# The last row's expert bias terms in halves of 256 tokens, and its two output tiles made and stored one by one

## The chip, the core and the metric

The kernel runs on one NeuronCore of a Trainium2 chip. The metric is the device time of one launch in microseconds (us). Five engines work side by side and meet through semaphores: TensorE (PE in the profile; its weight loads are PEld) multiplies matrices into PSUM, VectorE (DVE) and ScalarE (ACT) work elementwise, GpSimd (POOL) works elementwise in SBUF, and SyncE (SP) issues DMAs.

## The reference, cut to what matters

The program is one transformer layer with adaptive layer norm: an attention part with its own MLP, then a feed-forward part with a router and low-rank experts. Four rows of 512 tokens with 256 features are computed. The change concerns the last step of the second part:

```
h = _layernorm(x) * (1 + cb) + sb
gate_base, up_base = xf @ Wg.T, xf @ Wu.T
base_out = silu(gate_base) * up_base @ Wd.T
topw, topi = top_k(softmax(xf @ Wr.T), 2)
expert_w = sum(one_hot(topi, E) * topw[..., None])
for each expert e:
    h_e = silu(gate_base + g_lora_e) * (up_base + u_lora_e)
    acc += (h_e @ Ad_e.T @ Bd_e.T * SCALING) * expert_w[:, e]
x = x + gb * (base_out + acc)
```

Each token has two experts. The 16-wide products with `Ad` of all 8 experts stand on 128 partitions. They are multiplied by a mask that holds each token's expert weight on the 16 partitions of its expert and zero elsewhere, once for the first-ranked and once for the second-ranked expert, and added. One product with the stacked `Bd` then gives both experts' term at once. "Expert bias terms" in the title means this sum and its product with `Bd`.

## The kernel before

Activations lie with the features on partitions: a tile is 128 features by 512 tokens, and a row of the batch has two such tiles (KT = 2). The kernel is written without a scheduler. Each engine has its own block of code, a helper `row_steps(row, is_last)` that is called for the four rows in turn, and the order in it is the engine's order; semaphores with counted values tie the blocks together. In rows 0 to 2 the next row's attention work is interleaved with the end of this row; in the last row nothing follows.

The last steps of a row, by engine:

- TensorE runs the feed-forward products; `down(m, v)` multiplies tile m of variant v (0 base, 1 and 2 the two ranked experts) by `wd` into PSUM banks 6 and 7, or by `ad` into bank v - 1. The last two, `down(FT - 1, 1)` and `down(FT - 1, 2)` (L1835 and L1838), signal `z_ready` once each.
- VectorE multiplies banks 0 and 1 by the masks `picks_t[2]` and `picks_t[3]` (L1367), and adds the two (L1370) into `silu_out[0]`. Each instruction signals `z_steps`, and the sum waits for the two products.
- TensorE waits for the third `z_steps` and multiplies the sum by the two halves of `bd`, 128x512 each in fp32, adding onto banks 6 and 7 (L1882). Such an fp32 product shows as two MATMUL records. The last one signals `y_ready`.
- VectorE waits for `y_ready` and forms two tiles, bank times the gate column plus the residual `h` (L1376), into `pair_tmp`, which is the same memory as `out_tiles`. The second signals `out_ready`.
- SyncE waits for `out_ready` and stores both tiles by one DMA of 512 KB (L510), signalling `stored`. Behind the last row it waits for `stored` before the program ends.

The masks (`picks_t`) are ready long before. `P` is 128, `S` 512, `B` 4.

Of the kernel before, what the change touches and what calls it, by code (L numbers as in the profile page):

```python
# [25 lines left out]
ALU = mybir.AluOpType  # L26
# [6 lines left out]
P = 128  # L33
B, S, D = 4, 512, 256
KT = D // P
# [127 lines left out]
def adaln_kernel(nc, x, smalls, wmod, wsplit, wplain, consts, masks, out):  # L163
    with ExitStack() as ctx:
# [45 lines left out]
        bank = ctx.enter_context(nc.psum_tensor("bank", [P, 8, S], F32))  # L210
# [6 lines left out]
        def plain(name):  # L217
            at, width = PLAIN[name]
            return w_plain[:, at:at + width]
# [153 lines left out]
        def out_bank(half, t):  # L373

            return bank[:, ((0, 1), (2, 5))[half][t], 0:S // 2]
# [65 lines left out]
        @block.sync  # L441
        def _(sp):
            def load_chunk(c):
                for at, to, width in chunk_runs(c):
                    sp.dma_start(stages[c][:, to:to + width], wsplit[:, at:at + width])\
                        .then_inc(chunk_loaded[c].sem, 16)

            sp.dma_start(h_next[:], x[0]).then_inc(x_loaded.sem, 16)
            sp.dma_start(small[:], smalls).then_inc(small_loaded.sem, 16)
            sp.dma_start(const[:, FIRST_CONST:], consts[:, FIRST_CONST:]).then_inc(const_loaded.sem, 16)  # L450
            wm_parts = [t.rearrange("p (k c) -> p k c", k=KT) for t in (wm, wmod)]
            front_cols, other_cols = slice(0, 2 * D), slice(2 * D, 6 * D)
            sp.dma_start(wm_parts[0][:, :, front_cols], wm_parts[1][:, :, front_cols]).then_inc(wmod_loaded[0].sem, 16)
            load_chunk(0)
            sp.dma_start(wm_parts[0][:, :, other_cols], wm_parts[1][:, :, other_cols]).then_inc(wmod_loaded[1].sem, 16)
            load_chunk(1)
            load_chunk(5)
            load_chunk(3)
            sp.dma_start(const[:, 0:FIRST_CONST], consts[:, 0:FIRST_CONST]).then_inc(trig_loaded.sem, 16)
            sp.dma_start(mask[:], masks).then_inc(mask_loaded.sem, 16)  # L460
            load_chunk(2)
            at, width = PLAIN["o"]
            for half in range(2):

# [12 lines left out]
            def stack(row, ahead):  # L477
                for i in range(3):
                    stack_tile(sp, row, i, ahead)

            def highs_back(i):

                half, is_k = i // 2, i % 2
                dest, stack_of = (k_high, k_st) if is_k else (q_high, q_st)
                for gq in range(GQ):
                    src = stack_of[0:32, half * GQ + gq, :]
                    sp.dma_start(dest[32 * gq:32 * gq + 32, half, :].bitcast(F32), src.bitcast(F32))\
                        .then_inc(high_back[i].sem, 16)

            def row_steps(row, last):  # L490
                if not last:

                    sp.wait_ge(h_moved.sem, h_moved.count(row, 1))
                    load(h_next[:], row + 1, x_loaded)

                sp.wait_ge(out_ready.sem, out_ready.count(row, 0))
                half_stacked(sp, row, 1, 0)
                sp.wait_ge(high_back[2].sem, high_back[2].count(row, GQ * 16))
                load(x_res, row, res_loaded)
                if not last:  # L500
                    stack(row, 1)

                    for half in range(2):
                        half_stacked(sp, row, half, 1)
                    sp.wait_ge(gu_ready.sem, gu_ready.count(row, FF_STEPS.index((FT - 1, 0)) + 1))
                    for i in (1, 0, 3, 2):
                        highs_back(i)

                sp.wait_ge(out_ready.sem, out_ready.count(row, 1))
                sp.dma_start(out[bass.ds(row, 1)].rearrange("b p t s -> p (b t) s"), out_tiles)\  # L510
                    .then_inc(stored.sem, 16)

            stack_tile(sp, 0, 0, 0)

            sp.wait_ge(rope_hi.sem, 2)
            stack_parts(sp, 1, (0,))
            sp.wait_ge(chunk_lo[3].sem, 1)
            sp.wait_ge(rope_hi.sem, 4)
            stack_parts(sp, 3, (0, 2), first_stacked)
            sp.wait_ge(rope_lo.sem, 4)  # L520
            stack_parts(sp, 3, (1,), first_stacked)
            sp.wait_ge(chunk_lo[2].sem, 1)
            stack_tile(sp, 0, 2, 0)
            sp.wait_ge(ones_set.sem, 1)
            sp.dma_start(k_st[MROW:KS, 4:8, :].bitcast(F32), k_st[MROW:KS, 0:4, :].bitcast(F32))\
                .then_inc(ones_back.sem, 16)
            for row in range(B):
                row_steps(row, row == B - 1)

            sp.wait_ge(stored.sem, stored.count(B - 1, 16))  # L530

        @block.gpsimd
        def _(pool):
# [441 lines left out]
        def _(dve):  # L975
# [172 lines left out]
            def row_steps(row, is_last):  # L1148
# [38 lines left out]
                for half in range(2):  # L1187
                    tokens = slice(half * S // 2, (half + 1) * S // 2)
                    for t in range(KT):
                        dve.wait_ge(o_proj.sem, o_proj.count(row, half * KT + t + 1))  # L1190
                        last = nc.vector.tensor_tensor(h[:, t, tokens], h[:, t, tokens], out_bank(half, t), ALU.add)
# [170 lines left out]

                if not is_last:
                    unit_max(row, 0, 1)
                for k in range(2):
                    dve.wait_ge(z_ready.sem, z_ready.count(row, k + 1))
                    nc.vector.tensor_tensor(silu_out[k], picks_t[2 + k], bank[:, k, :], ALU.mult)\  # L1367
                        .then_inc(z_steps.sem, 1)
                dve.wait_ge(z_steps.sem, z_steps.count(row, 2))
                nc.vector.tensor_tensor(silu_out[0], silu_out[0], silu_out[1], ALU.add).then_inc(z_steps.sem, 1)  # L1370
                if not is_last:
                    unit_max(row, 1, 1)

                dve.wait_ge(y_ready.sem, y_ready.count(row, 1))
                for t in range(KT):
                    last = nc.vector.scalar_tensor_tensor(pair_tmp[t], bank[:, 6 + t, :],  # L1376
                                                          columns(row, 5)[:, t:t + 1], h[:, t, :],
                                                          ALU.mult, ALU.add)
                last.then_inc(out_ready.sem, 1)


            head_columns()
# [34 lines left out]
        def _(pe):  # L1417
# [160 lines left out]
            def row_steps(row, is_last):  # L1578
# [75 lines left out]
                for kt, units, half in ((0, BLOCKS, 0), (0, BLOCKS, 1), (1, BLOCKS + BLOCKS // 2, 0), (1, UNITS, 1)):  # L1654
                    pe.wait_ge(ctx_done.sem, ctx_done.count(row, units))
                    for t in range(KT):
                        last = nc.tensor.matmul(out_bank(half, t), plain("o")[:, kt * D + t * P:kt * D + (t + 1) * P],
                                                ctx_n[:, kt, half * S // 2:(half + 1) * S // 2], start=kt == 0,
                                                stop=kt == KT - 1)
# [25 lines left out]
                for m in range(MT):  # L1685
# [6 lines left out]
                    if m == 0:  # L1692
                        last = first_up()
                    for part in range(2) if m else ():
                        last = normed(hi_lo("up"), 2 * INTER, slice(part * INTER + m * P, part * INTER + (m + 1) * P),
                                      bank[:, up_bank(m, part), :])
# [35 lines left out]
                for j in range(S // P):  # L1732
                    for kt in range(KT):
                        for c in range(0, P, 32):
# [3 lines left out]
                                                    start=kt == 0, stop=kt == KT - 1)  # L1738
# [138 lines left out]
                if not is_last:  # L1877
                    second_scores_for_max(row, 1)

                pe.wait_ge(z_steps.sem, z_steps.count(row, 3))  # L1880
                for t in range(KT):
                    last = nc.tensor.matmul(bank[:, 6 + t, :], plain("bd")[:, t * P:(t + 1) * P], silu_out[0],  # L1882
                                            start=False, stop=True, skip_group_check=True)
                last.then_inc(y_ready.sem, 1)

            def modulate(columns, where):

# [138 lines left out]
```

## Time and profile before

| | us |
|---|---|
| median of 3 runs | 663.03 |
| lowest and highest run | 661.91, 663.73 |
| the profiled execution's own time | 662.23 |
| its span, first to last instruction | 660.4 |
| TensorE busy in it | 620.9 |
| VectorE busy in it | 404.5 |

The times are device time of a whole launch. The profile is one execution recorded by the hardware profiler; its span is 1.8 us shorter than that execution's own time, which also holds what lies before the first and after the last instruction. In its rows each instruction has its engine and source line; an idle time of an engine is given with what ended it. Times on a timeline are us from the span's start.

### The profile page before, as it was taken

What the parts mean: (1) busy time and instruction counts of PE and PEld (TensorE: products, weight loads), DVE (VectorE), ACT (ScalarE), POOL (GpSimd) and SP (SyncE); (2) the same over time, 40 slices, a digit from 0 to 9 for tenths busy, and PEclk for the clock granted to TensorE, in tenths of its full rate; (3) what the DMA queues carried; (4) which work ended last, traced back from release to release, by engine and by line L of the source; (5) the groups of instructions that cost most, each with busy time, mean ns of one, the idle gap of its engine ahead of it and who ended that gap; (6) DMA issues with size and microseconds to landing.
All of it is one profiled execution on the core that took longest, in us unless ns stands there. A gap on an engine that the chain in (4) does not pass through costs nothing.

```text
span 660.4 us, 13983 instructions
## 1 busy us (share of the span) xinstructions
PE 620.9 (94%) x5816; PEld 424.5 (64%) x5816; DVE 404.5 (61%) x623; ACT 315.7 (48%) x478; POOL 185.2 (28%) x264
## 2 busy tenths in 40 slices
PE   5789999999999999999999999999999999969996
PEld 3545567567864667667884657766785566737783
DVE  2876644778467563668557554478647664447544
ACT  3736464356444346257443445437544435427442
POOL 1256640024016561034005662023102763000000
PEclk9989999999999999999999999999999999978999
DMA  8744000034022000025002100004202100000000
GB/s 324 243 116 130 15 2 2 1 83 110 1 59 98 5 2 2 1 49 145 1 24 72 66 1 3 1 13 117 65 0 64 66 2 3 1 1 0 1 1 32
DMA packets 16456, 31.77 MB, mean 48 GB/s; under 512 B 5060, under 2 KB 5828, under 8 KB 16260
## 3 DMA queue, kind: packets, MB, share of 16 engines
q1 hardware_dynamic: 14856, 27.98, 14.4%
q0 software_dynamic: 1152, 2.36, 1.4%
q8 instruction: 46, 0.75, 0.5%
q10 hardware_dynamic: 384, 0.52, 0.3%
q14 instruction: 18, 0.15, 0.1%
HBM read 12.99 MB, written 2.10 MB: 23 GB/s over the span
## 4 chain that ended last, share of the span: by engine, by line
PE 71%; DVE 14%; ACT 9%; issue 4%; DMA 0%; POOL 0%; DVEq 0%; SPq 0%; ACTq 0%; POOLq 0%
PE bank L1623 8%; PE bank L1533 7%; PE bank L1425 5%; PE bank L1429 5%; PE bank L1426 5%; PE bank L1710 4%; PE bank L1561 3%; PE bank L1595 3%; PE bank L1805 3%; PE bank L1569 3%; PE bank L1465 3%; PE bank L1807 3%; PE bank L1806 3%; PE bank L1831 2%; PE bank L1828 2%
## 5 line engine op out<-in xcount | busy, mean ns | idle before, releaser
L1144 DVE TENSOR_REDUCE neg_max<-bank 128x8 f32<-128x1024 f32 x64 | 77.7, 1223 | 47.8 <-PE bank L1561 47.7
L585 POOL TENSOR_SCALAR arena_r<-q_st,const 100x512 fp32r<-100x512 f32 x128 | 87.7, 702 | 48.6 <-ACT q_st L779 48.2
L1333 DVE TENSOR_TENSOR arena<-arena,bank 128x512 f32<-128x512 f32 (+1 forms) x72 | 49.5, 688 | 71.6 <-ACT arena L871 69.8
L1425 PE MATMUL bank<-n_hi,w_lo 128*128 128x512 f32 x184 | 79.5, 432 | 3.3 <-ACT n_hi L734 1.7
L1533 PE MATMUL bank<-mask 128*128 128x512 bf16 x256 | 78.9, 391 | 3.5 <-ACT n_hi L684 2.2
L871 ACT ACTIVATE arena<-bank 128x512 f32<-128x512 f32 (+1 forms) x72 | 43.1, 598 | 81.7 <-PE bank L1807 46.6
L1429 PE MATMUL bank<-n_lo,w_hi 128*128 128x512 f32 x184 | 74.1, 403 | 0.1
L808 ACT ACTIVATE tile_f<-bank 128x1024 f32<-128x1024 f32 x56 | 57.2, 1025 | 34.6 <-PE bank L1595 34.5
L1426 PE MATMUL bank<-n_hi,w_hi 128*128 128x512 f32 x184 | 73.7, 401 | 0.0
L566 POOL TENSOR_TENSOR k_wide<-n_lo,head_of 128x512 fp32r<-128x512 f32 x30 | 32.5, 1088 | 104.0 <-DMA n_lo<-k_st 104.0
L540 POOL TENSOR_TENSOR tile_f<-tile_f,const 128x512 f32<-128x512 f32 x16 | 22.3, 1395 | 118.7 <-ACT tile_f L720 118.7
L1623 PE MATMUL bank<-tile_f,v_ex 128*32 128x128 f32 x1024 | 52.5, 276 | 1.5 <-ACT tile_f L808 1.5
L1318 DVE TENSOR_TENSOR arena_r<-arena,arena_r 128x512 fp32r<-128x512 f32 (+1 forms) x72 | 51.3, 715 | 3.8 <-ACT arena_r L886 2.9
L1162 DVE RECIPROCAL arena<-bank 128x128 f32<-128x128 f32 x32 | 30.6, 957 | 37.2 <-PE bank L1623 37.2
L1595 PE MATMUL bank<-arena_r,k_st 100*128 100x512 f32 x128 | 52.9, 495 | 0.0
L779 ACT CAST q_st<-bank 4x512 fp32r<-4x512 f32 x32 | 18.5, 578 | 71.7 <-PE bank L1569 71.6
L1623 PE MATMUL bank<-tile_f,ones_ex 128*32 128x128 f32 x1024 | 51.6, 273 | 0.0
L886 ACT CAST arena_r<-arena 128x512 fp32r<-128x512 f32 (+1 forms) x72 | 44.0, 613 | 10.8 <-DVE arena L1333 3.7
L1425 PEld LDWEIGHTS bank<-n_hi,w_lo 128*128 128x128 f32 x184 | 35.2, 191 | 15.7 <-ACT n_hi L740 4.2
L1429 PEld LDWEIGHTS bank<-n_lo,w_hi 128*128 128x128 f32 x184 | 35.1, 191 | 10.4 <-DVE n_lo L1073 1.8
L1805 PE MATMUL bank<-arena_r,w_lo 128*128 128x512 f32 (+1 forms) x96 | 38.4, 400 | 2.6 <-DVE arena_r L1310 2.1
L1426 PEld LDWEIGHTS bank<-n_hi,w_hi 128*128 128x128 f32 x184 | 35.3, 192 | 8.5 <-issue 1.7
(180 smaller groups left out, 1168.8 us busy)
## 6 DMA issues: line engine op xcount, KB each, us to landing
q_st<-arena_r SPq DMA_DIRECT2D x96, 64.0 KB, 2.0
k_st<-arena_r SPq DMA_DIRECT2D x52, 64.0 KB, 2.0
k_st<-arena_r POOLq DMA_DIRECT2D x36, 64.0 KB, 2.4
h_next<-in_x SPq DMA_DIRECT2D x4, 512.0 KB, 3.6
tile_f<-in_x SPq DMA_DIRECT2D x4, 512.0 KB, 4.3
out<-arena SPq DMA_DIRECT2D x4, 512.0 KB, 2.8
n_lo<-k_st SPq DMA_DIRECT2D x24, 64.0 KB, 2.0
n_hi<-q_st SPq DMA_DIRECT2D x24, 64.0 KB, 2.0
```

Of the source, the lines that this page charges most:

```text
L585: last = nc.gpsimd.tensor_scalar(q_ex[u % 2][0:KS, :, hh, :], src, con("head")[0:KS, hh:hh + 1], 1.0, ALU.mult, ALU.mult)
L808: nc.scalar.activation(prob[a], scores, ACT.Exp, scale=SCALE).then_inc(exp_done.sem, 1)
L1144: nc.vector.tensor_reduce(neg_max[:, 2 * a:2 * a + 2, MROW:KS], slot(("s1", n)).rearrange("p a (h s) -> p a h s", s=P), AX_X, ALU.max, neg ...
L1318: nc.vector.tensor_tensor(to, pair_tmp[j % 2][0:width], ff_hl[j % 4][0][0:width].bitcast(F32), ALU.subtract)\
L1333: nc.vector.tensor_tensor(pair_tmp[n % 2][0:width], silu_out[n % 2][0:width], up, ALU.mult)\
L1425: nc.tensor.matmul(to, wl[:, at], n_hi[:, kt, :], start=kt == 0, stop=False)
L1426: nc.tensor.matmul(to, wh[:, at], n_hi[:, kt, :], start=False, stop=False)
L1429: last = nc.tensor.matmul(to, wh[:, at], n_lo[:, kt, :], start=False, stop=kt == KT - 1)
L1533: nc.tensor.matmul(to, mask[:, 0, :], mask[:, which:which + 1, :].broadcast_to([P, GH, P]), start=True, stop=False)
L1595: last = nc.tensor.matmul(to[:, g, :], k_st[0:KS, half * GQ + gq, blk * P:(blk + 1) * P], q_ex[u % 2][0:KS, gq], start=False, stop=True)
L1623: last = nc.tensor.matmul(tile, weights, prob[a][:, at:at + P], start=a == j == kind == 0, stop=a == j == 1, skip_group_check=True)
L1805: nc.tensor.matmul(to, wl[:, cols], ah, start=False, stop=False, skip_group_check=True)
```

## The change

In the last row alone, four things differ.

1. VectorE's second product (mask times bank 1) and the sum are each made in two instructions of 256 tokens, in the order product, sum, product, sum. The first product (mask times bank 0) stays whole. Each of the five signals `z_steps`.
2. TensorE multiplies each half of the sum by both halves of `bd` as soon as that half is there: four products of 256 columns instead of two of 512. In the second half each product signals `y_ready`, so that it is signalled once for each output tile.
3. VectorE waits for `y_ready` tile by tile, and each output tile signals `out_ready`.
4. SyncE stores each tile by its own DMA of 256 KB, and waits for both at the end.

The other rows keep their instructions; the only trace there is that VectorE's second output tile also names the wait for `y_ready`, at the count that the first has met.

```diff
@@ SyncE, row_steps @@
-                sp.wait_ge(out_ready.sem, out_ready.count(row, 1))
-                sp.dma_start(out[bass.ds(row, 1)].rearrange("b p t s -> p (b t) s"), out_tiles)\
-                    .then_inc(stored.sem, 16)
+                if last:
+                    for t in range(KT):
+                        sp.wait_ge(out_ready.sem, out_ready.count(row, t + 1))
+                        sp.dma_start(out[bass.ds(row, 1)].rearrange("b p t s -> p (b t) s")[:, t, :],
+                                     out_tiles[:, t, :]).then_inc(stored.sem, 16)
+                else:
...
-            sp.wait_ge(stored.sem, stored.count(B - 1, 16))
+            sp.wait_ge(stored.sem, stored.count(B - 1, KT * 16))
@@ VectorE, row_steps @@
-                for k in range(2):
-                    dve.wait_ge(z_ready.sem, z_ready.count(row, k + 1))
-                    nc.vector.tensor_tensor(silu_out[k], picks_t[2 + k], bank[:, k, :], ALU.mult)\
-                        .then_inc(z_steps.sem, 1)
-                dve.wait_ge(z_steps.sem, z_steps.count(row, 2))
-                nc.vector.tensor_tensor(silu_out[0], silu_out[0], silu_out[1], ALU.add).then_inc(z_steps.sem, 1)
+                dve.wait_ge(z_ready.sem, z_ready.count(row, 1))
+                nc.vector.tensor_tensor(silu_out[0], picks_t[2], bank[:, 0, :], ALU.mult).then_inc(z_steps.sem, 1)
+                dve.wait_ge(z_ready.sem, z_ready.count(row, 2))
+                if is_last:
+                    for half in range(2):
+                        tokens = slice(half * S // 2, (half + 1) * S // 2)
+                        nc.vector.tensor_tensor(silu_out[1][:, tokens], picks_t[3][:, tokens], bank[:, 1, tokens],
+                                                ALU.mult).then_inc(z_steps.sem, 1)
+                        dve.wait_ge(z_steps.sem, z_steps.count(row, 2 + 2 * half))
+                        nc.vector.tensor_tensor(silu_out[0][:, tokens], silu_out[0][:, tokens],
+                                                silu_out[1][:, tokens], ALU.add).then_inc(z_steps.sem, 1)
+                else:
...
-                dve.wait_ge(y_ready.sem, y_ready.count(row, 1))
                 for t in range(KT):
+                    dve.wait_ge(y_ready.sem, y_ready.count(row, t + 1 if is_last else 1))
                     last = nc.vector.scalar_tensor_tensor(pair_tmp[t], bank[:, 6 + t, :],
                                                           columns(row, 5)[:, t:t + 1], h[:, t, :],
                                                           ALU.mult, ALU.add)
-                last.then_inc(out_ready.sem, 1)
+                    if is_last or t == KT - 1:
+                        last.then_inc(out_ready.sem, 1)
@@ TensorE, row_steps @@
-                pe.wait_ge(z_steps.sem, z_steps.count(row, 3))
-                for t in range(KT):
-                    last = nc.tensor.matmul(bank[:, 6 + t, :], plain("bd")[:, t * P:(t + 1) * P], silu_out[0],
-                                            start=False, stop=True, skip_group_check=True)
-                last.then_inc(y_ready.sem, 1)
+                if is_last:
+                    for half in range(2):
+                        tokens = slice(half * S // 2, (half + 1) * S // 2)
+                        pe.wait_ge(z_steps.sem, z_steps.count(row, 3 + 2 * half))
+                        for t in range(KT):
+                            last = nc.tensor.matmul(bank[:, 6 + t, tokens], plain("bd")[:, t * P:(t + 1) * P],
+                                                    silu_out[0][:, tokens], start=False, stop=True,
+                                                    skip_group_check=True)
+                            if half:
+                                last.then_inc(y_ready.sem, 1)
+                else:
...
```

VectorE's instructions at the end of the last row, from the last lows of the feed-forward tiles (L1318) to the end, before:

```order
L1318 TENSOR_TENSOR arena_r<-arena,arena_r 64x512 [waits ff_hi] x2
L1367 TENSOR_TENSOR arena<-arena,bank 128x512 [waits z_ready] x2
L1370 TENSOR_TENSOR arena<-arena 128x512 [waits z_steps]
L1376 SCALAR_TENSOR_TENSOR arena<-bank,mod_all,h 128x512 [waits y_ready]
L1376 SCALAR_TENSOR_TENSOR arena<-bank,mod_all,h 128x512
```

and in the changed kernel, where the lines after L506 are numbered anew:

```order
L1324 TENSOR_TENSOR arena_r<-arena,arena_r 64x512 [waits ff_hi] x2
L1372 TENSOR_TENSOR arena<-arena,bank 128x512 [waits z_ready]
L1377 TENSOR_TENSOR arena<-arena,bank 128x256 [waits z_ready]
L1380 TENSOR_TENSOR arena<-arena 128x256 [waits z_steps]
L1377 TENSOR_TENSOR arena<-arena,bank 128x256
L1380 TENSOR_TENSOR arena<-arena 128x256 [waits z_steps]
L1391 SCALAR_TENSOR_TENSOR arena<-bank,mod_all,h 128x512 [waits y_ready] x2
```

Two instructions of 512 tokens have become four of 256, and the second output tile has a wait of its own. TensorE at the same place, from the last product with `ad` on, before:

```order
L1835 MATMUL bank<-arena_r,w_hi 128x512 [waits ff_hi]
L1838 MATMUL bank<-arena_r,w_lo 128x512 [waits ff_lo]
L1882 MATMUL bank<-arena,w_plain 128x512 [waits z_steps]
L1882 MATMUL bank<-arena,w_plain 128x512
L164 UNCONDITIONAL_BRANCH
```

and now:

```order
L1851 MATMUL bank<-arena_r,w_hi 128x512 [waits ff_hi]
L1854 MATMUL bank<-arena_r,w_lo 128x512 [waits ff_lo]
L1901 MATMUL bank<-arena,w_plain 128x256 [waits z_steps]
L1901 MATMUL bank<-arena,w_plain 128x256
L1901 MATMUL bank<-arena,w_plain 128x256 [waits z_steps]
L1901 MATMUL bank<-arena,w_plain 128x256
L164 UNCONDITIONAL_BRANCH
```

The two products have become four, in two groups with a wait ahead of each; nothing in front of them moved.

## Rows read from the trace of the kernel before

**Rows 1.** The head of the page, its engines, and the chain's shares by engine.
```profile
span 660.4 us, 13983 instructions
PE 620.9 (94%) x5816; PEld 424.5 (64%) x5816; DVE 404.5 (61%) x623; ACT 315.7 (48%) x478; POOL 185.2 (28%) x264
...
PE 71%; DVE 14%; ACT 9%; issue 4%; DMA 0%; POOL 0%; DVEq 0%; SPq 0%; ACTq 0%; POOLq 0%
```

**Rows 2.** The chain that ended last, its end: start us, us, what.
```profile
652.46 0.70 DVE arena L1367
653.16 0.02 issue
653.18 0.70 DVE arena L1370
653.88 0.04 issue
653.93 2.00 PE bank L1882 x4
655.93 0.02 issue
655.95 0.75 DVE arena L1376
656.70 0.66 DVEq L164
```

**Rows 3.** Timeline 652:661: start, us, engine, line, out<-in, [idle before <-releaser].
```profile
653.93 1.98 PE L1882 MATMUL bank<-arena,w_plain 128*128 128x512 f32 x4 [1.51 <-DVE arena L1370]
654.46 0.19 PEld L1882 LDWEIGHTS bank<-arena,w_plain 128*128 128x128 f32 x1 [0.24 <-issue]
654.89 0.19 PEld L1882 LDWEIGHTS bank<-arena,w_plain 128*128 128x128 f32 x1 [0.24 <-issue]
655.95 1.41 DVE L1376 SCALAR_TENSOR_TENSOR arena<-bank,mod_all,h 128x512 f32<-128x512 f32 x2 [2.08 <-PE bank L1882]
657.39 0.34 SPq L510 DMA_DIRECT2D out<-arena  x1
```

**Rows 4.** Waits of SyncE, 640:661: us in total, times, longest.
```profile
SPq L164 <- DMA out<-arena: 2.3, 1, 2.3
```

**Rows 5.** Instruction groups of VectorE by form: xcount | busy us, mean ns | idle before.
```profile
L1367 DVE TENSOR_TENSOR arena<-arena,bank 128x512 f32<-128x512 f32 x8 | 5.2, 682 | 0.1
L1370 DVE TENSOR_TENSOR arena<-arena 128x512 f32<-128x512 f32 x4 | 2.8, 692 | 0.1
L1191 DVE TENSOR_TENSOR h<-h,bank 128x256 f32<-128x256 f32 x16 | 6.5, 421 | 4.5 <-PE bank L1657 4.4
L1276 DVE TENSOR_TENSOR arena<-arena 128x256 f32<-128x256 f32 x4 | 1.7, 425 | 0.1
L1376 DVE SCALAR_TENSOR_TENSOR arena<-bank,mod_all,h 128x512 f32<-128x512 f32 x8 | 5.6, 747 | 3.0 <-PE bank L1882 3.0
```

**Rows 6.** Output projection of the last row: the chain, then the timeline.
```profile
561.52 0.78 DVE h L1191 x2
...
558.99 3.72 PE L1657 MATMUL bank<-arena,w_plain 128*128 128x256 f32 x16
```

**Rows 7.** Lines L1882 and L1657: min/median/max ns of the passes, first and last start.
```profile
L1882 PE MATMUL bank<-arena,w_plain x16: 592/592/697, 203.3 to 655.3; 128*128 128x512 f32 x16
L1657 PE MATMUL bank<-arena,w_plain x64: 379/379/483, 100.2 to 562.3; 128*128 128x256 f32 x64
```

**Rows 8.** Half-microsecond windows behind the store; last columns PEclk, DMA share, GB/s.
```profile
657.50:658.00 0.50, 0.00 (x0) 0.00 (x0) 0.00 (x0) 0.00 (x0) 0.00 (x0) 1.00 0.00 0
658.00:658.50 0.50, 0.00 (x0) 0.00 (x0) 0.00 (x0) 0.00 (x0) 0.00 (x0) 1.00 0.59 238
658.50:659.00 0.50, 0.00 (x0) 0.00 (x0) 0.00 (x0) 0.00 (x0) 0.00 (x0) 1.00 1.01 410
659.00:659.50 0.50, 0.00 (x0) 0.00 (x0) 0.00 (x0) 0.00 (x0) 0.00 (x0) 0.65 0.99 401
659.50:660.00 0.50, 0.00 (x0) 0.00 (x0) 0.00 (x0) 0.00 (x0) 0.00 (x0) 0.50 0.02 0
```

**Rows 9.** Landing of the four stores L510, then of the 64 KB copies L487.
```profile
DMA to landing us min/median/max: 2.6/2.8/3.1
...
DMA to landing us min/median/max: 1.9/2.0/2.4
```

**Rows 10.** Waits of the whole span that nothing shown explains: total, times, longest.
```profile
PEld bank L1425 <- issue: 3.6, 8, 1.9
```

**Rows 11.** Windows of one microsecond: PE, PEld, DVE, ACT, POOL busy, PEclk, DMA.
```profile
650.00:651.00 1.00, 0.70 (x3) 0.18 (x1) 0.97 (x3) 0.71 (x2) 0.00 (x0) 1.00 0.00 0
651.00:652.00 1.00, 0.93 (x3) 0.45 (x3) 0.97 (x3) 0.00 (x0) 0.00 (x0) 1.00 0.00 0
652.00:653.00 1.00, 0.42 (x1) 0.10 (x1) 0.93 (x2) 0.00 (x0) 0.00 (x0) 1.00 0.00 0
654.00:655.00 1.00, 1.00 (x3) 0.52 (x4) 0.00 (x0) 0.00 (x0) 0.00 (x0) 1.00 0.00 0
```

More of the change, by code:

```diff
@@ L507, in row_steps @@
                         highs_back(i)
-                sp.wait_ge(out_ready.sem, out_ready.count(row, 1))
-                sp.dma_start(out[bass.ds(row, 1)].rearrange("b p t s -> p (b t) s"), out_tiles)\
-                    .then_inc(stored.sem, 16)
+                if last:
[4 more added lines that the diff above has]
+                else:
+                    sp.wait_ge(out_ready.sem, out_ready.count(row, 1))
+                    sp.dma_start(out[bass.ds(row, 1)].rearrange("b p t s -> p (b t) s"), out_tiles)\
+                        .then_inc(stored.sem, 16)
             stack_tile(sp, 0, 0, 0)
@@ L1364, in row_steps @@
                     unit_max(row, 0, 1)
-                for k in range(2):
-                    dve.wait_ge(z_ready.sem, z_ready.count(row, k + 1))
-                    nc.vector.tensor_tensor(silu_out[k], picks_t[2 + k], bank[:, k, :], ALU.mult)\
-                        .then_inc(z_steps.sem, 1)
-                dve.wait_ge(z_steps.sem, z_steps.count(row, 2))
-                nc.vector.tensor_tensor(silu_out[0], silu_out[0], silu_out[1], ALU.add).then_inc(z_steps.sem, 1)
+                dve.wait_ge(z_ready.sem, z_ready.count(row, 1))
[10 more added lines that the diff above has]
+                else:
+                    nc.vector.tensor_tensor(silu_out[1], picks_t[3], bank[:, 1, :], ALU.mult).then_inc(z_steps.sem, 1)
+                    dve.wait_ge(z_steps.sem, z_steps.count(row, 2))
+                    nc.vector.tensor_tensor(silu_out[0], silu_out[0], silu_out[1], ALU.add).then_inc(z_steps.sem, 1)
                 if not is_last:
                     unit_max(row, 1, 1)
-                dve.wait_ge(y_ready.sem, y_ready.count(row, 1))
                 for t in range(KT):
+                    dve.wait_ge(y_ready.sem, y_ready.count(row, t + 1 if is_last else 1))
                     last = nc.vector.scalar_tensor_tensor(pair_tmp[t], bank[:, 6 + t, :],
@@ L1878, in row_steps @@
                     second_scores_for_max(row, 1)
-                pe.wait_ge(z_steps.sem, z_steps.count(row, 3))
-                for t in range(KT):
-                    last = nc.tensor.matmul(bank[:, 6 + t, :], plain("bd")[:, t * P:(t + 1) * P], silu_out[0],
-                                            start=False, stop=True, skip_group_check=True)
-                last.then_inc(y_ready.sem, 1)
+                if is_last:
[9 more added lines that the diff above has]
+                else:
+                    pe.wait_ge(z_steps.sem, z_steps.count(row, 3))
+                    for t in range(KT):
+                        last = nc.tensor.matmul(bank[:, 6 + t, :], plain("bd")[:, t * P:(t + 1) * P], silu_out[0],
+                                                start=False, stop=True, skip_group_check=True)
+                    last.then_inc(y_ready.sem, 1)
             def modulate(columns, where):
```

## Prediction

> **What bounds the kernel now.** I read the head of the page first, then the chain of work that ended last, then the last nine microseconds of the timeline, since the diff's computing branches are taken in the last row of the batch alone. Over the whole span the kernel is bound by TensorE: it is busy for 620.9 of 660.4 us and holds 71% of the chain [rows 1]. The end is another case. From 652.46 us the chain leaves dense TensorE work and becomes a relay in which one engine works at a time [rows 2, 3]: VectorE multiplies (0.70) and adds (0.70), TensorE multiplies by `bd` (2.00), VectorE forms two output tiles (0.75, the second ending at 655.95 + 1.41 = 657.36), SyncE issues one store at 657.39. The profile's chain stops in VectorE's own drain at that point; the wait table shows what really holds the end, SyncE's 2.3 us wait for the store [rows 4]. That wait starts at 657.39 + 0.34 = 657.73, so the data is confirmed at about 660.03, and the closing handshake takes the other 0.37 us to 660.4. So the tail from 652.46 is 7.94 us long, 1.2% of the span, and nothing overlaps in it. The change can win only there.
>
> **Halves on VectorE.** The second product and the sum, 0.68 and 0.69 us for 128x512, become two of each over 256 tokens. An elementwise instruction of the same kind on 128x256 takes 421 ns with a PSUM input and 425 ns from SBUF [rows 5]. A half therefore costs more than half, by about 0.08 us each, and VectorE is 0.32 us busier for the four. The first instruction starts when the second product's bank is complete, at 652.46 as before: product of half 0 to 652.88, 0.02 for the handover, sum of half 0 to 653.33. The handover to TensorE takes 0.05 (653.88 to 653.93 before [rows 2]), so TensorE starts at 653.38 instead of 653.93. The product of half 1 waits for nothing that is late: it follows the sum's start by about 0.39 (two of the 128x256 form took 0.78 in the chain [rows 6]), starts at 653.29 and ends at 653.71; its sum ends at 654.16, and half 1 can start on TensorE at 654.21.
>
> The Trainium skill speaks against this part: "VectorE: DVE Perf Modes", section "Rules for kernel authors", advises fewer operations rather than fewer semaphores in a chain of dependent ones. By that rule alone the split would lose its 0.32 us; the rows agree that each instruction carries a fixed part, but only 0.16 us of it comes before TensorE's new start, against 0.55 us of earlier start.
>
> **Halves on TensorE.** Each fp32 product shows as two passes. In the 128x512 form four passes took 1.98 us, the last one 0.592 long, so one follows the other by 0.46, or by 0.43 once the first has paid 0.10 for its weights (the loads start at 653.93, 654.46 and 654.89) [rows 3, 7]. The output projection uses the same form with 256 columns: 16 passes in 3.72 us with a last one of 0.379, so (3.72 - 0.379)/15 = 0.223 each [rows 6, 7]. That is the row nearest to the new instructions, and I take it: half the columns cost half the time, although the weights are loaded twice (0.19 each, within 0.223). Half 0 holds TensorE from 653.38 to 653.38 + 0.10 + 4 x 0.223 = 654.37. Half 1 was ready at 654.21, so it follows without a gap, with 0.16 us to spare. If that cover is gone the loss is small, since the next two steps have slack of their own: tile 0 is complete at 654.37 + 0.22 + 0.38 = 654.97, tile 1 at 655.42, against 655.91 for both before.
>
> **Tiles one by one.** VectorE starts tile 0 at 655.01 instead of 655.95. Two such instructions took 1.41 with 0.746 for one [rows 3, 5], so the second starts 0.66 after the first, at 655.67; tile 1 has been there since 655.42, so its new wait is already met. It ends at 656.42 against 657.36. **Gain on the computing side: 0.94 us.** Of this the early wait for tile 0 alone would bring 0.66 (tile 1 would then wait for the 655.91 of before, and end at 656.70), and the halves bring 0.28.
>
> **Stores one by one.** Of the old store's 2.64 us from issue to landing, the 16 DMA engines were busy for 0.5 x (0.59 + 1.01 + 0.99) = 1.30 us, from about 658.2 to 659.5 [rows 8]: 0.8 us pass before the data moves and 0.53 after. The last store is now half as large, 256 KB, and its data takes 0.65. Tile 0's store is issued at 655.79, its data moves from 656.6 to 657.25; tile 1's is issued at 656.45, after the 0.35 us that SyncE needs for the first, its data moves from 657.25 to 657.9 and is confirmed at 658.42. The two transfers just fit behind one another. **Gain: another 0.65 us.** The bounds of this term come from two kinds of row: at worst the smaller store lands no sooner than the whole one (2.6 to 3.1 us over the four stores), gain 0; at best it lands like a 64 KB copy, 1.9 to 2.0 us, gain 0.75 [rows 8, 9]. I take 0.65, since it comes from the busy time of this very transfer.
>
> **Costed at nothing.** In the other three rows the second tile's instruction gains a wait on a count that it has already met, and TensorE and VectorE have attention work around it; even 0.08 us each (the overlap of two such instructions, 0.746 - 0.66) would be hidden under the other rows' TensorE work. The larger final count of SyncE costs nothing by itself. No instruction crosses a queue's boundary, and no transfer of another kind runs in the tail.
>
> **The sum.** 0.94 + 0.65 = 1.59 us, all on the path. The profiled execution took 662.23 us for a span of 660.4; it becomes 660.6 for a span of 658.8. It lies 0.8 below the median of 663.03, which I carry over: 663.03 - 1.6 = **661.4 us**, 0.24% less. A measurement of this kernel can tell about 0.3%, or 1.99 us, from no change; the three runs of before alone spread over 1.8 us.
>
> **Rivals.**
> *The store doesn't shrink.* Halving a tile's rows in HBM from 4 KB to 2 KB could cost the transfers what their size saves. For it: no such pair of stores is in the trace. Against it: the old store moved at 401 to 410 GB/s, an even stream that shows no large cost per store [rows 8]. Then 0.94 remains: 662.1 us. The Trainium skill bears on this, in "DMA: Bandwidth & Descriptors", section "Bandwidth": it asks for large transfers and lists 0.95 us for 64 KB and 6.15 us for 1 MB of engine time. By the line between these two, an estimate, two stores of 256 KB would take 0.6 us longer than one of 512 KB and the change would gain about 1.0; but by the same line one of 512 KB takes 3.4 us, where the trace has 1.30. Chance 0.10.
>
> *A stall eats the gain.* The program has waits that nothing in the profile explains; the longest on TensorE's weight queue is 1.9 us [rows 10]. Two more matmuls and some waits shift the code in the tail. One such wait there would end the run at 661.4 + 1.9 = 663.3 us. Against it: the tail of before has only waits of 0.24 of this kind [rows 3]. Chance 0.04.
>
> *The clock falls in the tail: slower.* TensorE's granted clock is 1.00, its level of 2.4 GHz, through all of the relay, with gaps of up to 1.5 us, and falls to 0.50, that is 1.2 GHz, only from about 659.2, some 3 us after the last matmul [rows 3, 8, 11]. If it fell at 650, where TensorE's work has thinned out, its work from there on would take twice as long: 0.70 + 0.93 + 0.42 = 2.05 us in the three stretches up to 653 [rows 11] and some 2.0 in the halves. With all of it on the path 4.05 us are added and 1.6 taken off: 663.03 - 1.6 + 4.05 = 665.5 us. It decides only if the clock falls before half 0 starts at 653.4, which costs the 2.0; a fall between the halves costs 4 x 0.223 = 0.9 and leaves a gain of 0.7. Against it: the gap in front of the last products gets shorter, 0.95 us instead of 1.5. Chance 0.03.
>
> *The change does less than it says:* half 1 waits for the whole of half 0 on VectorE and TensorE, and the output tiles are still made after both. Then only the store's 0.65 and some tenths remain, 662.2. The order of the instructions speaks against it. Chance 0.03.
>
> **How the numbers follow.** The forecast has 0.80. Within it the true gain lies between 1.2 and 1.8 (bounds above), and the spread of two medians, some 0.7 us, is laid over it. That puts about 0.3 of the forecast's weight beyond 1.99, and it is where all of "faster" comes from: 0.26. The clock rival and a little of the stall rival give slower by over 0.3%: 0.04. The rest, 0.70, is within 0.3%. The range reaches down to a gain of 1.8 with 1.0 of spread, 660.2, and up to the rival in which the store does not shrink (662.1) with 0.7 of spread, 662.8.
>
> **What would show it right or wrong.** TensorE's first 128x256 product should start about 0.95 us after the last pass of the product with `ad`, where it was 1.5 (652.43 to 653.93); eight passes of about 0.22 should follow without a gap. VectorE's first output tile should start before TensorE's last pass ends, and the second 0.66 after the first. Two stores 0.66 apart, the DMA engines busy for 1.3 us in one piece, and the end 3.01 - 0.65 = 2.4 us after the last store's issue. It is wrong if there is a gap between the halves, if the DMA engines are busy for clearly more than 1.3 us in total, or if the clock in the relay is below 1.00.

## The result and the profile after

The changed kernel took 660.77 us in the median of 19 runs, the kernel before 662.91 us in 19 runs beside it. The ratio is 0.9967 with a 95% interval of 0.9956 to 0.9979: 2.1 us less, between 1.4 and 2.9. Run again with the experiments (e2) it gave 0.9971 (0.9955 to 0.9986).

The profile does not show this where I looked for it. The head of the changed kernel's page:

```profile
span 657.7 us, 13994 instructions
PE 620.8 (94%) x5820; PEld 425.9 (65%) x5820; DVE 404.7 (62%) x625; ACT 316.0 (48%) x478; POOL 185.2 (28%) x264
```

Four matmul records and two VectorE instructions more than in [rows 1], and a span 2.7 us shorter. The chain's end, to be laid beside [rows 2]:

```profile
649.29 0.44 PE bank L1854
649.73 0.02 issue
649.75 0.43 DVE arena L1377
650.18 0.02 issue
650.21 0.43 DVE arena L1380
650.64 0.04 issue
650.68 3.79 PE bank L1901 x8
654.48 0.02 issue
654.50 0.75 DVE arena L1391
```

I call the stretch from the end of the last pass with `ad` to the end of the span the relay. Before it took 660.4 - 652.43 = 7.97 us. Here it starts at 649.73 and takes 657.7 - 649.73 = 7.97 us as well. The halves of VectorE are as predicted, 0.43 each, and TensorE starts 0.95 us after the last pass with `ad` instead of 1.50. But the eight half passes with `bd` take 3.79 us, where 0.10 + 7 x 0.223 + 0.38 = 2.04 was expected, and the whole 2.7 us stand in front of the relay, in code that the change does not touch. The windows say why the passes are slow (columns as in [rows 11], the clock third from the end):

```profile
649.00:650.00 1.00, 0.71 (x2) 0.19 (x1) 0.92 (x2) 0.00 (x0) 0.00 (x0) 0.94 0.00 0
650.00:650.50 0.50, 0.00 (x0) 0.00 (x0) 0.47 (x2) 0.00 (x0) 0.00 (x0) 0.50 0.00 0
651.00:651.50 0.50, 0.50 (x2) 0.41 (x2) 0.42 (x1) 0.00 (x0) 0.00 (x0) 0.50 0.00 0
654.00:655.00 1.00, 0.46 (x2) 0.00 (x0) 0.90 (x2) 0.00 (x0) 0.00 (x0) 0.50 0.00 0
```

The granted clock fell from 1.00 to 0.50, from 2.4 to 1.2 GHz, at about 649.9 us, before the products with `bd`. In [rows 8, 11] it fell only behind all of TensorE's work. SyncE's side is as forecast: two stores in

```profile
654.43 1.20 SPq L512 DMA_DIRECT2D out<-arena  x2
```

each 0.34 long, so the second was issued at 655.29, and the span ends 2.41 us later, where it was 3.01 (657.39 to 660.4 [rows 3]).

So there were two open questions: is the change worth anything when the clock is equal, and do the 2.7 us in front belong to it?

### The profile page after: what moved, and what is told of

It reads as the page before. It is cut to its first block, busy times and chain, and to the rows that moved or that the text cites. A ratio compares the mean times of both kernels' runs of the same rounds, so it can differ in the third digit from the quotient of the medians.

```text
span 657.7 us, 13994 instructions
## 1 busy us (share of the span) xinstructions
PE 620.8 (94%) x5820; PEld 425.9 (65%) x5820; DVE 404.7 (62%) x625; ACT 316.0 (48%) x478; POOL 185.2 (28%) x264
## 4 chain that ended last, share of the span: by engine, by line
PE 73%; DVE 14%; ACT 9%; issue 4%; DMA 1%; SPq 0%; DVEq 0%; ACTq 0%
PE bank L1639 8%; PE bank L1549 7%; PE bank L1441 5%; PE bank L1442 5%; PE bank L1445 5%; PE bank L1726 4%; PE bank L1577 3%; PE bank L1611 3%; PE bank L1821 3%; PE bank L1585 3%; PE bank L1481 3%; PE bank L1823 3%; PE bank L1822 3%; PE bank L1847 2%; PE bank L1844 2%
## 5 line engine op out<-in xcount | busy, mean ns | idle before, releaser
L1549 PE MATMUL bank<-mask 128*128 128x512 bf16 x256 | 77.8, 386 | 3.4 <-ACT n_hi L690 2.2
```

The costliest lines, as they stand in the source:

```text
L1549: nc.tensor.matmul(to, mask[:, 0, :], mask[:, which:which + 1, :].broadcast_to([P, GH, P]), start=True, stop=False)
```

## The experiments

Three theories were on the table. A: the change saves 1.6 us in the relay, and where the clock falls differs between executions. B: the changed kernel itself makes the clock fall. C: the earlier start of the relay belongs to the change. A fourth, D, came up after the first four runs: gaps in TensorE's work bring the falls, and filling them holds the clock.

### e1 and e2: both kernels again

No edit.

> The kernel before, unchanged, for a second profile. The relay is measured from the end of the last pass with `ad` to the end of the span; in the first profile it was 660.4 - 652.43 = 7.97 us. Theory A (the clock's place in the tail is a matter of the single execution, and the change saves 1.6 us at the full clock): if the granted clock is 1.00 in the product with `bd`, 7.95 to 8.0 us again; if it is 0.50 there, the 1.98 us of the product doubles and the relay takes about 9.8. Theory B (the changed kernel itself makes the clock fall): the clock is 1.00 here. Theory C (the 2.7 us by which the changed kernel's profile reached the relay earlier belong to the change): the last pass with `ad` ends at 652.4 within 0.5 us again; under A it may end 2 us earlier or later.

> The changed kernel, unchanged, for a second profile. In the first one the relay took 657.7 - 649.73 = 7.97 us with the clock at 0.50 in all eight half passes. Theory A: with the clock at 1.00 the relay takes 6.4 us, at 0.50 8.0 us, and which of the two it is changes from profile to profile. Theory B: the clock is 0.50 again and the relay 8.0 us. Theory C: the last pass with `ad` ends at 649.7 within 0.5 us again.

e1 took 1.0005 (0.9991 to 1.002) of the time of before. Its profile, the kernel before for the second time, has the chain

```profile
651.43 0.45 PE bank L1838
651.87 0.02 issue
651.90 0.70 DVE arena L1367
652.60 0.02 issue
652.62 0.70 DVE arena L1370
653.32 0.04 issue
653.36 3.79 PE bank L1882 x4
657.16 0.03 issue
657.18 0.75 DVE arena L1376
```

and a span of 661.7 us. The product with `bd` takes 3.79 us instead of the 2.00 of [rows 2], and the clock has already fallen ahead of it:

```profile
652.00:653.00 1.00, 0.00 (x0) 0.00 (x0) 0.97 (x2) 0.00 (x0) 0.00 (x0) 0.63 0.00 0
```

The relay is 661.7 - 651.88 = 9.8 us, as A says. So the kernel before has the fall too, and B is out: my first profile of it was one that happened to be spared. e2 reached the relay at 650.35 and ended at 658.4, with the clock at 0.50 again: 8.05 us. At the low clock the change saves 9.8 - 8.0 = 1.8 us.

### e3, e4, e5: the parts one by one

e3 makes products and sum whole again and keeps the single tiles and stores:

```diff
 # VectorE, and likewise TensorE
-                if is_last:
+                if False:
                     for half in range(2):
 # TensorE, whole products
-                    last.then_inc(y_ready.sem, 1)
+                        if is_last or t == KT - 1:
+                            last.then_inc(y_ready.sem, 1)
```

> The change without its halves: product, sum and the products with `bd` stay whole, the output tiles and the stores go one by one. At the full clock tile 0 is complete after two passes, 1.1 us after TensorE starts, so its forming starts 0.86 us earlier than before, but tile 1 waits for the last pass: the second tile ends 0.66 us earlier, the smaller last store brings 0.65. Relay 7.97 - 1.31 = 6.66 us under my terms; if the store brings nothing 7.3; with the clock at 0.50 some 1.8 us more in either case, 8.5. Time against before: -1.3 us.

e4 keeps the halves alone:

```diff
-                    dve.wait_ge(y_ready.sem, y_ready.count(row, t + 1 if is_last else 1))
+                    dve.wait_ge(y_ready.sem, y_ready.count(row, KT if is_last else 1))
-                    if is_last or t == KT - 1:
+                    if t == KT - 1:
                         last.then_inc(out_ready.sem, 1)
 # SyncE: one store, and a final wait for 16
```

> The halves alone: VectorE's second product, the sum and the products with `bd` in halves, but both output tiles wait for both, and one store of 512 KB. At the full clock the last pass ends at 655.42 instead of 655.91 on the first profile's scale, so the relay takes 7.97 - 0.5 = 7.5 us. With the clock at 0.50 the eight half passes take as long as four whole ones, 3.8 us, 9.3 us in all. If halves cost more on TensorE than 0.223 us each, it shows here: 8.0 or more would mean that they gain nothing.

e5 is e3 with both tiles made after both products, so that only the stores are split:

```diff
-                    dve.wait_ge(y_ready.sem, y_ready.count(row, t + 1 if is_last else 1))
+                    dve.wait_ge(y_ready.sem, y_ready.count(row, KT if is_last else 1))
```

> The kernel before with one part of the change: the last row's two output tiles are signalled and stored one by one, but both are made after both products, and products and sum stay whole. The four profiles so far that had the granted clock at 0.50 or partly so in the product with `bd` make the clock the open question; this part does not touch TensorE. The last store of 256 KB brings 0.65 us at either clock: relay 7.97 - 0.65 = 7.3 us at 1.00 and 9.8 - 0.65 = 9.15 us at 0.50. If the second store gained nothing it would be 9.8.

By time none of the three can be told from before with certainty: 0.9992 (0.9975 to 1.0009), 0.9986 (0.997 to 1.0002) and 0.9995 (0.998 to 1.0011). e3's 0.5 us is under the expected 1.3, which its interval (1.7 us faster to 0.6 slower) doesn't exclude. The relays say more. e5 has the clock at 0.50 through the whole product with `bd` and takes 661.3 - 652.10 = 9.2 us, against 9.15 expected: the smaller last store is worth 0.6 at the low clock. e3 takes 660.6 - 652.52 = 8.1 and e4 658.9 - 649.95 = 8.95 us, but the clock changed within the product with `bd`: in e3 it came back there, and the product took 3.40 us, in e4 it fell only there (window `651:652` at 0.63, TensorE at work since 650.91), and it took 3.48. They can be compared with neither level and settle nothing about their part. e4 also reached the relay at 649.95, e3 and e5 at 652.5 and 652.1. Up to here the early starts went with the halves, as C would have it.

### e6, e7, e8: filling TensorE's gaps

A filler is a product whose result nobody reads: here bf16, the identity with a mask, into bank 3, which nobody reads any more. In e7:

```diff
+                def keep_warm(n):
+                    if is_last:
+                        for _ in range(n):
+                            nc.tensor.matmul(bank[:, 3, :], mask[:, 0, :],
+                                             mask[:, 1:2, :].broadcast_to([P, S // P, P]), start=True, stop=True)
...
+                keep_warm(1)
                 down(FT - 1, 1)
+                keep_warm(1)
                 down(FT - 1, 2)
+                keep_warm(4)
```

e6 has `keep_warm(2)` in the last place, and e8 is the kernel before with the fillers of e7.

> The changed kernel plus four products nobody reads, all in the last row on TensorE: one bf16 product of the identity and a mask (128x512, some 0.21 us at the full clock) ahead of each of the last two products with `ad`, and two behind them, where TensorE waits for VectorE. Theory D (the clock falls because TensorE's work thins out in front of the relay, and filling the gaps holds it): the clock stays at 1.00 up to the last half pass in the profile, relay 6.4 us, and the median is 1 to 1.6 us below that of the changed kernel, so 3 to 3.5 below before. Theory A alone (where the clock falls is a matter of the execution and four fillers do not change it): relay 8.0 us as in the two profiles of the changed kernel, time as e2, 0.997 of before.

> As e6, but with four fillers behind the last product with `ad`, which fill the 0.95 us of TensorE's wait at the full clock. Theory D: as e6, more surely: relay 6.4 us at 1.00. If the clock falls all the same, the four fillers take 0.43 us each and end after the sum of half 0, so the products with `bd` start up to 0.6 us late: relay 8.3 to 8.6 us, and the kernel is no better than e2.

> The kernel before plus the same six fillers (one ahead of each of the last two products with `ad`, four behind). They fill 0.85 of the 1.5 us of TensorE's wait. Theory D: relay 7.97 us at 1.00, some 1.2 us faster than before in the median, since about two thirds or more of its executions would otherwise have the product with `bd` at 0.50. Theory A alone: relay 9.8 us, same time as before.

e7's chain:

```profile
651.94 0.45 PE bank L1854
652.39 0.02 issue
652.41 0.43 DVE arena L1377
652.84 0.02 issue
652.87 0.43 DVE arena L1380
653.30 0.04 issue
653.34 1.58 PE bank L1910 x6
654.92 0.02 issue
654.94 0.75 DVE arena L1391
```

and its windows:

```profile
651.00:652.00 1.00, 1.00 (x4) 0.41 (x3) 0.97 (x2) 0.00 (x0) 0.00 (x0) 1.00 0.00 0
652.00:653.00 1.00, 1.00 (x5) 0.37 (x5) 0.67 (x3) 0.00 (x0) 0.00 (x0) 1.00 0.00 0
654.00:655.00 1.00, 1.00 (x7) 0.82 (x5) 0.14 (x2) 0.00 (x0) 0.00 (x0) 1.00 0.00 0
```

The clock is 1.00 up to the end of the products, tile 0 is complete six passes after TensorE starts, 1.58 us, where the prediction had 654.97 - 653.38 = 1.59. The relay takes 658.8 - 652.39 = 6.41 us. The prediction's sum was 7.97 - 1.59 = 6.38. e6 has 658.9 - 652.43 = 6.47 and e8, the old relay with the clock held, 660.7 - 652.76 = 7.94 us. At the full clock the change saves 1.5 us.

In time e6 stands at 0.9951 (0.9933 to 0.9969) of before, e7 at 0.9945 (0.9925 to 0.9965), and e8 at 0.9983 (0.9965 to 1.0001), which is not clear of no change. D holds for the relay: six of the seven profiles without fillers there have the fall in it, none of the seven with fillers (e6 to e12).

Both e6 and e7 reached the relay at 652.4 with the halves in place, so the halves alone do not bring an early start. The profiles leave a doubt: without e9, five of the seven with halves reached it early and none of the six without. The lists of all runs remove it. Of the 86 runs of the kernel before that stand beside e1 to e12, seven have a span of 658.2 to 658.7 us. Its relay took at least 7.94 us in every profile, so in these runs it was reached at 650.8 or earlier. The kernel before has the early start too, and C is out.

### e9: the gap at the start

What does go with the early start is the clock in two stretches, the first of them between 44 and 52 us. The eight profiles in which the window `45:50` has a clock of 0.50 to 0.59 and `50:55` one of 0.73 to 0.87 (before, e1, e3, e5, e6, e7, e8, e12) reach the relay at 651.9 to 652.8; the six with at least 0.66 and 1.00 (the changed kernel, e2, e4, e9, e10, e11) at 649.7 to 650.9. Both e4 and e10 had no fall there at all. The second stretch is 580 to 600 us, where the clock falls in all fourteen profiles. The table at the end of this part has both: with a mean of 0.66 to 0.69 in the window `45:55` and 0.74 in `580:600` the relay comes late, with 0.83 and 0.83, or 1.00 and 0.74, it comes early. In e7:

```profile
42.00:44.00 2.00, 0.35 (x4) 0.10 (x1) 1.14 (x3) 1.95 (x4) 0.76 (x2) 1.00 0.61 146
44.00:46.00 2.00, 1.43 (x4) 0.42 (x4) 0.47 (x1) 0.72 (x2) 2.00 (x3) 0.61 0.25 57
46.00:48.00 2.00, 2.00 (x7) 0.50 (x6) 1.23 (x1) 0.00 (x0) 1.38 (x2) 0.50 0.47 112
```

TensorE waits here 2.2 us for ScalarE (`PE bank L1549 <- ACT n_hi L690`), and the clock is low behind it. The wait alone does not decide it: it is 2.2 us long in all profiles but e9's, also in e4 and e10, where the clock stayed at 1.00. e9 is e7 with nine fillers in that gap:

```diff
             max_transposed(0, 0, 0)
+            pe.wait_ge(v_copied.sem, 1)
+            for _ in range(9):
+                nc.tensor.matmul(bank[:, 7, :], mask[:, 0, :],
+                                 mask[:, 1:2, :].broadcast_to([P, S // P, P]), start=True, stop=True)
```

> The kernel of e7 plus nine of the same unread products near the start, into bank 7, where TensorE waits 2.2 us (42.3 to 44.6 in e7's profile) for the first highs to come back. In most profiles the granted clock is 0.50 for 3 to 7 us right behind that gap, and the relay is reached 2 us earlier in those where this stretch is short. Theory D (gaps on TensorE bring the falls): the clock is 1.00 from 44 to 52 us, the last pass with `ad` ends near 650.4 instead of 652.4, and the time is about 2 us below e7's, 0.991 to 0.992 of before. Otherwise: the fall is still there, and the nine products change nothing (at the full clock they take 1.9 of the 2.2 us).

```profile
42.00:44.00 2.00, 2.00 (x14) 1.20 (x13) 1.34 (x3) 1.60 (x3) 0.26 (x1) 1.00 0.73 172
44.00:46.00 2.00, 1.71 (x8) 0.48 (x6) 0.76 (x1) 1.23 (x3) 2.00 (x3) 1.00 0.30 70
46.00:48.00 2.00, 1.83 (x10) 0.80 (x8) 1.79 (x2) 0.00 (x0) 1.88 (x3) 1.00 0.41 97
```

The clock stays at 1.00, the last pass with `ad` ends at 650.28, and the relay takes 6.42 us. One profile could be chance, since e4 and e10 had no fall there either; but all six runs of e9 have spans of 656.3 to 656.7 us, as the profiled one. The later fall, near 590 us, is still there:

```profile
590.00:595.00 5.00, 3.40 (x46) 2.25 (x49) 2.82 (x4) 3.97 (x5) 0.00 (x0) 0.50 0.00 0
```

The kernel's median is 658.36 us, 0.9933 (0.9912 to 0.9954) of before. That is 0.9 us under e7, not 2, and the intervals of the two overlap: the fall it removes is not in every execution. Its six runs lie between 658.15 and 658.53, those of e7 between 658.40 and 660.64. By its median it is the fastest version measured, and by its runs the most even one.

### e10 and e11: which gap of the relay

e10 has only the `keep_warm(4)` behind the last product with `ad`, e11 only the two `keep_warm(1)` in front.

> The changed kernel plus only the four fillers behind the last product with `ad`. Which gap brings the fall in the relay? If it is the one behind the last product with `ad` (0.95 us), the clock holds, relay 6.4 us, time as e7 (0.9945). If it is the thinner stretch in front of it, where TensorE works for 0.7 of each us, the clock falls as in the changed kernel and the fillers get in the way: relay 8.3 to 8.6.

> The changed kernel plus only the two fillers ahead of the last two products with `ad`; the 0.95 us behind them stays empty. If the thin stretch brings the fall, the clock holds and the relay takes 6.4 us; if the gap of the relay itself does, the clock falls in it or right behind it and the relay takes 8.0 us, time as e2 (0.997).

Both held the clock: relays 656.5 - 650.01 = 6.5 and 657.3 - 650.88 = 6.4 us, ratios 0.9955 (0.9936 to 0.9973) and 0.996 (0.9942 to 0.9979). In these two profiles filling either gap was enough. That is not shown to be more than chance: one of the seven profiles without fillers was spared too. For e10 the run list even speaks against it. Two of its twelve runs have a mean clock of 0.984 and spans of 659.8 and 659.9 us, as four of the 19 runs of the changed kernel do (0.984, 660.0 to 660.9), and no run of e6, e7, e9, e11 or e12 has. No profile of such a run was taken.

### e12: the halves at the full clock

e3 with e7's fillers.

> e3 (tiles and stores one by one, products and sum whole) with the fillers of e7, so that both are compared at the full clock. By my terms the halves are worth 0.28 us: relay 6.69 us here against the 6.41 of e7, time 0.3 us above e7. If the relay is 7.0 or more, the halves are worth more than I took; if it is 6.4, nothing.

Relay 659.2 - 652.49 = 6.7 us with the clock at 1.00, against 6.69 expected; the halves are worth 0.3 us. The time is 0.9967 (0.995 to 0.9985), 0.8 us above e7, with intervals that overlap.

All profiles in one table, with the mean granted clock of two windows outside the relay:

| kernel | clock 45:55 | clock 580:600 | last `ad` pass ends | span | relay | clock in the products with `bd` |
|---|---|---|---|---|---|---|
| before, first profile | 0.67 | 0.74 | 652.43 | 660.4 | 7.97 | 1.00 |
| before, e1 | 0.67 | 0.74 | 651.88 | 661.7 | 9.8 | 0.50 |
| before, filled (e8) | 0.66 | 0.74 | 652.76 | 660.7 | 7.9 | 1.00 |
| changed, first profile | 0.83 | 0.83 | 649.73 | 657.7 | 7.97 | 0.50 |
| changed, e2 | 0.83 | 0.83 | 650.35 | 658.4 | 8.05 | 0.50 |
| changed, filled (e6) | 0.66 | 0.74 | 652.43 | 658.9 | 6.47 | 1.00 |
| changed, filled (e7) | 0.69 | 0.74 | 652.39 | 658.8 | 6.41 | 1.00 |
| changed, filled early too (e9) | 1.00 | 0.74 | 650.28 | 656.7 | 6.42 | 1.00 |
| changed, end filled (e10) | 1.00 | 0.74 | 650.01 | 656.5 | 6.5 | 1.00 |
| changed, middle filled (e11) | 0.83 | 0.83 | 650.88 | 657.3 | 6.4 | 1.00 |
| whole products (e3) | 0.66 | 0.74 | 652.52 | 660.6 | 8.1 | 0.50, then 1.00 |
| halves alone (e4) | 1.00 | 0.74 | 649.95 | 658.9 | 8.95 | 1.00, then 0.50 |
| stores alone (e5) | 0.66 | 0.74 | 652.10 | 661.3 | 9.2 | 0.50 |
| whole products, filled (e12) | 0.66 | 0.74 | 652.49 | 659.2 | 6.7 | 1.00 |

## Why the prediction was right, and where it was not

**The size.** 661.4 us was forecast, against 663.03; 660.77 was measured against 662.91, so a gain of 2.1 (1.4 to 2.9) where 1.6 stood. The range held the time and the forecast gain lies in the interval. My likeliest class, a change within 0.3%, did not come: the measured 0.33% is just over the bound, to which I gave 0.26. Its interval, 0.21 to 0.44%, has the bound inside, so the class itself is not settled.

**Halves on VectorE.** Right: 0.43 and 0.43, and TensorE's start 0.95 us after the last pass with `ad`.

**Halves on TensorE.** Right at the clock they were costed for: six passes in 1.58 us, no gap between the halves. The row with 256 columns from the output projection [rows 6] was the right price. The Trainium skill's advice for fewer VectorE operations ("VectorE: DVE Perf Modes", "Rules for kernel authors") did not decide it: e12 against e7 shows the halves to gain 0.3 us with two instructions more.

**Tiles one by one.** Right: e7's two stores take 1.00 us from the first's start to the second's end, 0.34 of it the second, so the tiles end 0.66 apart. e12 puts tiles and stores together at 7.94 - 6.7 = 1.2 us against the 1.31 forecast.

**Stores one by one.** 0.65 was forecast and 0.6 measured: from the last store's issue to the end 3.0 us in the four profiles with one store and 2.4 to 2.5 in the ten with two, at either clock. The two transfers do follow one another, but move a little slower. e7's windows behind the stores:

```profile
656.50:657.00 0.50, 0.00 (x0) 0.00 (x0) 0.00 (x0) 0.00 (x0) 0.00 (x0) 1.00 0.88 328
657.00:657.50 0.50, 0.00 (x0) 0.00 (x0) 0.00 (x0) 0.00 (x0) 0.00 (x0) 1.00 1.01 373
657.50:658.00 0.50, 0.00 (x0) 0.00 (x0) 0.00 (x0) 0.00 (x0) 0.00 (x0) 1.00 0.92 348
```

0.5 x (0.88 + 1.01 + 0.92) = 1.41 us of busy DMA engines, where one store of the same bytes had 1.30 [rows 8]. So the first rival, "the store doesn't shrink", holds for 0.05 of its 0.65 us. The Trainium skill's figures for small transfers ("DMA: Bandwidth & Descriptors", section "Bandwidth") made the two stores, by an estimate from them, 0.6 us longer in sum; the windows have 0.11, and the measurement decides.

**The step that failed** is the clock. "TensorE's granted clock is 1.00 ... through all of the relay" was read from one execution and taken for all; I gave a fall 0.03. Of the seven profiles without fillers in the relay, six had the fall within the products with `bd` or ahead of them. My own sign of being wrong, "if the clock in the relay is below 1.00", came true in the first profile of the changed kernel. The rival was also priced on one side only: it charged the changed kernel with the fall and compared it with a kernel that keeps 1.00. Both have it. That the time still came out near the forecast is luck in this point: the fall was missing on both sides of the sum and nearly cancels. With both at 0.50 the change is worth 1.8 us: 0.55 for TensorE's earlier start, 0.66 because tile 0 is formed while TensorE still works on tile 1, and 0.6 for the store, which makes 1.81. The passes cost the same on both sides and drop out. It is more than at the full clock, since VectorE no longer limits: the last tile is there before its turn at 1.00, but not at 0.50 (654.48 in the chain). So the gain is 1.5 to 1.8 us by the clock's place; the rest of the 2.1 measured is inside the interval, and how long the clock was low in the two stretches ahead of the relay adds some 2 us of scatter between runs, as the table shows.

The lists of all runs agree, if runs are matched to profiles by mean clock and span. That matching is an inference. Of the kernel before, beside e1 to e12 and in e1, 27 runs have e1's mean clock of 0.980 and a median span of 662.1 us, and 8 have the 0.986 of the first profile and 660.2. Of the changed kernel (the result and e2), 8 runs have 0.981 or 0.984 and 660.1, and 2 have 0.987 and 659.0. So at like clocks the changed kernel is 1.2 to 2.0 us shorter, and where the relay comes late it is spared the fall in 8 of 35 runs before and in 2 of 10 after: about as often.

**What stays open.** Where exactly a fall comes and why some executions are spared; whether e10's or e11's fillers alone hold the clock always; how much a filled wait ahead of the fall at 580 to 600 us would give, which nobody tried; and how tiles and stores share the 1.2 us at the full clock, since each was measured alone only at the low one or not at all.

## What to carry to other kernels

In a tail where one engine works at a time, count each hand-over on its own: a half-sized first piece, a per-tile wait and a smaller last store each gave what the rows of similar instructions promised, and they add up. Before a stretch is costed from one profile, look at the granted clock in it in more than one execution, and price a fall for both kernels. Where TensorE waits in front of work on the path, a few unread products in the wait can be worth as much as the change itself: here the relay takes 6.41 instead of 8.0 us with six matmuls. In the medians that is about 1.5 us (660.77 for the changed kernel, 659.24 for e7), but their ratios to before, 0.9967 and 0.9945, have intervals that just overlap, so the gain in time is not shown beyond the noise.

## What the runs showed of the hardware

The granted clock fell from 1.00 to 0.50 although TensorE never waited for more than 1.0 to 1.5 us in the relay; in the changed kernel's first profile it was busy for 0.65 and 0.71 of the two microseconds ahead of the fall. The gap in the relay does not bring the fall alone. By the windows' means the clock fell at 649.9 in that profile, 0.15 us into the gap; in e4 it fell at 651.3, when TensorE had been at work again since 650.91. Fillers of some 0.2 us each held it in all seven filled profiles (e6 to e12). The Trainium skill names the mechanism in "TensorE: Matmul & The Clock Gate", section "HAM oscillation — how this bites in real kernels": waits between groups of matmuls bring the low clock back. Its case has waits of 3 to 5 us for DMA. The falls here came behind shorter waits, of 2.2 us near the start and at most 1.5 in the relay, and the same 2.2 us brought none in e4 and e10; so the trace agrees with the kind of cause and not with the length. e7 and e9 agree with its remedy, to keep TensorE's work together. That one fp32 pass of 128x256 takes 0.22 us at the full clock and (3.78 - 0.63)/7 = 0.45 at the low one was as expected.
